# A GNN layer and a mixture of experts: all eight experts over every row, or each row sent to its two

## The chip, the cores and the metric

The kernel runs on one core of a Trainium2 chip. The metric is the device time of one execution in microseconds (us), without a profiler. The profile and the trace are of another execution, taken with the hardware profiler, and have a span of their own. A core has five engines that run side by side: PE (TensorE, matmuls), DVE (VectorE), ACT (ScalarE), POOL (GpSimd) and SP (SyncE, which issues DMAs). They wait for each other through semaphores.

## The reference, cut to what matters

```python
x, src, dst = ...          # x: 12500 x 256 f32; 200000 edges; dst is sorted, int(12500 * u**2)
h = layernorm(x)           # no gain or bias
agg = segment_sum(h[src], dst, 12500)
z = relu(((1 + eps) * h + agg) @ gW1 + gb1) @ gW2 + gb2
y = x + relu(layernorm(z + h) * ggamma + gbeta)
xn = layernorm(y) * fgamma + fbeta
top_w, top_e = top_k(xn @ fWr + fbr, 2)          # 8 experts
w = softmax(top_w)
for each row: out = y + sum over its two experts e of w_e * (gelu(xn @ fW1[e] + fb1[e]) @ fW2[e] + fb2[e])
# fW1[e]: 256 x 512, fW2[e]: 512 x 256
```

As `dst` is a squared random number, edges crowd at the low rows: the first window of 128 rows has many times the edges of the last.

## The kernel before, in words

The rows are padded to 12800, 100 windows of 128 rows. **A first block** (lines up to 380) normalises all rows and writes them into a table in HBM, `normed_rows`, as two f16 parts of 256 (high and low, 1 KB a row). It also works out, for each window, at which edge tile (128 edges) it begins and how many batches of U = 6 tiles it has.

**The second block** walks 25 steps of four windows. Step b takes one window from each quarter of the rows, so that each step has some 8 to 16 batches, and only the last has 34. There are 317 batches in all. For each, POOL copies 6 columns of row numbers (`idx_now`, L530) and issues six indirect DMAs (L534), each of which gathers 128 rows of the table into one of the G = 4 places of `ring`. DVE builds a 128x768 0/1 matrix (`onehot`, L1008), and PE sums the rows into the window's accumulator with six matmuls (L564). POOL waits at L528 until PE has freed a place.

Then for the step's four windows: z = h + agg (DVE L1040, L1044), turned on PE (L601), two GNN products (L616, L627), the residual (L1049, L1056), three layernorms (DVE L1066 to L1084, ACT L860), the router's product (L650), the two largest of eight (DVE L1127 to L1143) and the gates (L1152 to L1163).

**The experts** run one step behind. A body of the loop holds in its slots the 32 pieces of the FFN of step b-1 and, spread between them, the GNN part of step b. All eight experts run over all 512 rows: 32 `expert_in` (six matmuls of 512 columns, L684), gelu on ACT (twice, L878), the low part on DVE (L1191), 32 `expert_out` (12 matmuls of 256 columns, L697), and `y += wf * psum` on DVE (L1199), where `wf` is zero for the six experts that a row has not chosen. The expert weights are split into f16 parts during the first step.

The order on every engine is that in which the code is written; the slots only say between which pieces a part is put. PE, DVE, ACT and POOL each walk their own copy of the list.

```python
for i, (at, most) in enumerate(PARTS):      # PE: the sums of the next step's first window, in parts
    if n == at and not last:
        ...
PARTS = ((12, 2), (14, 1), (16, 1), (18, 1), (20, 1), (22, 1), (25, 1), (28, None))
```

Of the kernel before, what the change touches and what calls it, by code (L numbers as in the profile page):

```python
# [9 lines left out]
P = 128  # L23
D, KD = 256, 2
# [7 lines left out]
TC = 13  # L32
TPAD = TC * P

NOWHERE = ROWS
U = 6
DIV_BITS = 12
DIV_MUL = (1 << DIV_BITS) // U + 1
assert all(n * DIV_MUL >> DIV_BITS == n // U for n in range(TILES + U + 1))
G = 4  # L40
TCOLS = TILES + U + 1
# [5 lines left out]
ZN = 8  # L47
LAG = 5
NE = E * KH

PARTS = ((12, 2), (14, 1), (16, 1), (18, 1), (20, 1), (22, 1), (25, 1), (28, None))
RSQRT_SEED = float(0x5F3759DF)

# [30 lines left out]
def gnn_moe_kernel(nc, x, src_cols, dst_cols, dst_rows, gW1, gb1, gW2, gb2, geps, ggamma, gbeta,  # L84
                   fgamma, fbeta, fWr, fbr, fW1, fb1, fW2, fb2, out):
    table = nc.dram_tensor("normed_rows", (ROWS, 2 * D), F16, kind="Internal").ap()
    with ExitStack() as ctx:
# [8 lines left out]
        src_idx = sb("src_idx", [P, TCOLS], I32)  # L96
# [3 lines left out]
        lo_row = sb("lo_row", [1, 128], I32)  # L100
        nb_row = sb("nb_row", [1, 128], I32)
        rounds = sb("rounds", [1, 8], I32)
# [3 lines left out]
        iota8 = sb("iota8", [P, 8])  # L106
        zeros16 = sb("zeros16", [P, 512], F16)
# [4 lines left out]
        fgs, fbs = sb("fgs", [P, KD]), sb("fbs", [P, KD])  # L112
        fWrs, fbrs = sb("fWrs", [P, KD, E]), sb("fbrs", [P, E])
        fb1s = sb("fb1s", [P, E * KH])
        fb2s = sb("fb2s", [E, D])
        small = sb("small", [P, 5, 2 * CH])
        iota_k = sb("iota_k", [P, 2, P])

# [3 lines left out]


        with ExitStack() as first:
# [9 lines left out]
            rows_i = fsb("rows_i", [P, TC, P], I32)  # L134
            tmin, tmax = fsb("tmin", [P, TC]), fsb("tmax", [P, TC])
            base_end = fsb("base_end", [P, WINDOWS])
            tnum_i = fsb("tnum_i", [P, TC], I32)
            tnum = fsb("tnum", [P, 2, TC])
            base_i = fsb("base_i", [P, WINDOWS], I32)
            iota_i = fsb("iota_i", [P, P], I32)  # L140
            m1 = fsb("m1", [P, TC, WINDOWS])
            m2 = fsb("m2", [P, TC, WINDOWS])
# [3 lines left out]
            row_f = fsb("row_f", [1, 2, WINDOWS])  # L146
            total = fsb("total", [1, 1])
# [10 lines left out]
            ident_ready = first.enter_context(nc.semaphore("ident_ready"))  # L158
            act_chain = first.enter_context(nc.semaphore("act_chain0"))
# [4 lines left out]
            @block.sync  # L164
            def _(sp):
                for u in range(XB):
                    sp.dma_start(xin[u][:], x_chunk[u]).then_inc(x_in[u], 16)
                for dst, source in ((rows_i[:], dst_rows.rearrange("(c p) e -> p c e", p=P)), (dst_i[:], dst_cols),
                                    (src_idx[:], src_cols)):
                    sp.dma_start(dst, source).then_inc(edges_in, 16)  # L170
                for c in range(CHUNKS):
                    if c + XB < CHUNKS:
                        sp.wait_ge(x_free, 1)
                        sp.sem_inc(x_free, -1)
                        sp.dma_start(xin[c % XB][:], x_chunk[c + XB]).then_inc(x_in[c % XB], 16)
                    sp.wait_ge(pair_ready, 1)
                    sp.sem_inc(pair_ready, -1)
                    sp.dma_start(table_chunk[c], pair[c % 2][:]).then_inc(pair_out[c % 2], 16)

# [8 lines left out]
            def _(pool):  # L188
                pool.memset(ident[:], 0.0).then_inc(pool_chain, 1)
                pool.wait_ge(pool_chain, 1)  # L190
                pool.sem_inc(pool_chain, -1)
                pool.affine_select(out=ident[:], in_=ident[:], compare_op=ALU.not_equal, fill=1.0, base=0,
                                   pattern=[[-1, P]], channel_multiplier=1).then_inc(ident_ready, 1)
                pool.iota(tnum_i[:], pattern=[[P, TC]], base=0, channel_multiplier=1)
                pool.iota(base_i[:], pattern=[[-P, STEPS], [STEPS * P, WPS]], base=(STEPS - 1) * P,
                          channel_multiplier=0)
                pool.iota(iota_i[:], pattern=[[1, P]], base=0, channel_multiplier=0)
                pool.memset(zeros16[:], 0.0)
                pool.memset(lo_row[:], 0)
                pool.memset(nb_row[:], 1 << 20).then_inc(pool_const, 1)  # L200
# [15 lines left out]
            def _(act):  # L216
                with nc.allow_non_contiguous_dma(reason="small constants, once"):
# [5 lines left out]
                        (fgs[:], fgamma.rearrange("(k p) -> p k", p=P)), (fbs[:], fbeta.rearrange("(k p) -> p k", p=P)),  # L223
                        (fWrs[:], fWr.rearrange("(k p) e -> p k e", p=P)), (fbrs[:], fbr.partition_broadcast(P)),
                        (fb1s[:], fb1.rearrange("e (j p) -> p (e j)", p=P)), (fb2s[:], fb2),
# [36 lines left out]
            def _(dve):  # L262
                def moments(c0, u):
# [6 lines left out]
                    dve.wait_ge(chain, 1)  # L270
                    dve.sem_inc(chain, -1)
# [3 lines left out]
                    dve.wait_ge(chain, 1)  # L275
                    dve.sem_inc(chain, -1)
# [8 lines left out]
                    dve.wait_ge(chain, 1)  # L285
                    dve.sem_inc(chain, -1)
# [6 lines left out]
                dve.wait_ge(edges_in, 48)  # L293
# [4 lines left out]
                dve.tensor_copy(iota8[:], iota_i[:, 0:8])  # L298

                dve.tensor_scalar(tnum[:, 0, :], tnum_i[:], 1.0, None, ALU.add)  # L300
                dve.tensor_scalar(tnum[:, 1, :], tnum_i[:], -1.0, float(TILES), ALU.mult, ALU.add)
                dve.tensor_reduce(tmin[:], rows_i[:], AX_X, ALU.min)
                dve.tensor_reduce(tmax[:], rows_i[:], AX_X, ALU.max).then_inc(chain, 1)
                dve.wait_ge(chain, 1)
                dve.sem_inc(chain, -1)

                def over_k(a):
                    return a.unsqueeze(2).broadcast_to([P, TC, WINDOWS])

                def over_t(a):  # L310
                    return a.unsqueeze(1).broadcast_to([P, TC, WINDOWS])

# [3 lines left out]
                dve.wait_ge(chain, 1)  # L316
                dve.sem_inc(chain, -1)
                dve.tensor_tensor(m1[:], m1[:], m2[:], ALU.mult).then_inc(chain, 1)
                dve.wait_ge(chain, 1)
                dve.sem_inc(chain, -1)  # L320
                for n in range(2):
                    dve.tensor_tensor(m2[:], m1[:], over_k(tnum[:, n, :]), ALU.mult).then_inc(chain, 1)
                    dve.wait_ge(chain, 1)
                    dve.sem_inc(chain, -1)
                    dve.tensor_reduce(ends[:, n, :], m2[:].rearrange("p c k -> p k c"), AX_X, ALU.max).then_inc(chain, 1)
                    dve.wait_ge(chain, 1)
                    dve.sem_inc(chain, -1)
# [5 lines left out]
                dve.wait_ge(chain, 1)  # L333
                dve.sem_inc(chain, -1)
                dve.tensor_scalar(lo_k[0:WINDOWS, :], ends_k[0:WINDOWS, 1:2], -1.0, float(TILES),
                                  ALU.mult, ALU.add).then_inc(chain, 1)
                dve.wait_ge(chain, 1)
                dve.sem_inc(chain, -1)
                dve.tensor_scalar(lo_k[0:WINDOWS, :], lo_k[0:WINDOWS, :], float(TILES - 1), None, ALU.min).then_inc(chain, 1)
                dve.wait_ge(chain, 1)  # L340
                dve.sem_inc(chain, -1)
                dve.tensor_tensor(nt_k[0:WINDOWS, :], ends_k[0:WINDOWS, 0:1], lo_k[0:WINDOWS, :],
                                  ALU.subtract).then_inc(chain, 1)
                dve.wait_ge(chain, 1)
                dve.sem_inc(chain, -1)
                dve.tensor_scalar(nt_k[0:WINDOWS, :], nt_k[0:WINDOWS, :], 1.0, float(U - 1),
                                  ALU.max, ALU.add).then_inc(chain, 1)
                dve.wait_ge(chain, 1)
                dve.sem_inc(chain, -1)
# [3 lines left out]
                dve.tensor_copy(lo_row[:, 0:WINDOWS], psum[0:1, 1, 0:WINDOWS])  # L353
                dve.tensor_scalar(nb_row[:, 0:WINDOWS], psum[0:1, 1, P:P + WINDOWS], float(DIV_MUL), None,
                                  ALU.mult).then_inc(chain, 1)
                dve.wait_ge(chain, 1)
                dve.sem_inc(chain, -1)
                dve.tensor_scalar(nb_row[:, 0:WINDOWS], nb_row[:, 0:WINDOWS], DIV_BITS, None,
                                  ALU.logical_shift_right).then_inc(chain, 1)
                dve.wait_ge(chain, 1)  # L360
                dve.sem_inc(chain, -1)
                dve.tensor_copy(row_f[:, 0, :], nb_row[:, 0:WINDOWS]).then_inc(chain, 1)
                dve.wait_ge(chain, 1)
                dve.sem_inc(chain, -1)
                dve.tensor_reduce(total[:], row_f[:, 0, :], AX_X, ALU.add).then_inc(chain, 1)
                dve.wait_ge(chain, 1)
                dve.sem_inc(chain, -1)
                dve.tensor_scalar(rounds[:, 0:1], total[:], float(G - 1), None, ALU.add).then_inc(chain, 1)
                dve.wait_ge(chain, 1)
                dve.sem_inc(chain, -1)  # L370
                dve.tensor_scalar(rounds[:, 1:2], rounds[:, 0:1], G.bit_length() - 1, None,
                                  ALU.logical_shift_right).then_inc(chain, 1)
                dve.wait_ge(chain, 1)
                dve.sem_inc(chain, -1)
# [17 lines left out]

# [3 lines left out]
        w1hi, w1lo = sb("w1hi", [P, E, KD, H], F16), sb("w1lo", [P, E, KD, H], F16)  # L396
        w2hi, w2lo = sb("w2hi", [P, E, KH, D], F16), sb("w2lo", [P, E, KH, D], F16)
        b2s = sb("b2s", [E, D])
# [6 lines left out]
        t = sb("t", [P, WPS, D])  # L405
        bstats = sb("bstats", [P, WPS, 6])
# [3 lines left out]
        xThi = [sb(f"xThi{s}", [P, KD, WPS * P], F16) for s in range(2)]  # L410
        xTlo = [sb(f"xTlo{s}", [P, KD, WPS * P], F16) for s in range(2)]
# [7 lines left out]
        wsel = sb("wsel", [P, WPS, E])  # L419
        wf = [sb(f"wf{s}", [P, WPS, E]) for s in range(2)]  # L420
        wfT = xT32[0:E, 0, :]
        y = [sb(f"y{s}", [P, WPS, D]) for s in range(2)]
        g32 = sb("g32", [P, 4, WPS * P])
        hid_hi = [sb(f"hid_hi{s}", [P, KH, WPS * P], F16) for s in range(2)]
# [6 lines left out]
        def f1(c):  # L431
            return psum[:, 2 + c % 2, :]
# [953 lines left out]
```

## Time and profile before

| | |
|---|---|
| median of 3 runs, no profiler | 3614.79 us (3614.36 to 3615.37) |
| the profiled execution: span | 4460.6 us, 71888 instructions |
| its mean granted TensorE clock | 0.878 of full |
| PE busy | 3289.1 us (74%), 18723 instructions |
| DVE busy | 2022.5 us (45%) |
| ACT busy | 1472.6 us (33%) |
| POOL busy | 2079.4 us (47%), 2263 instructions |

The span runs from the first to the last instruction of the core. The profiled execution is 846 us longer than the median of the runs: it is one execution with the profiler on. Busy times of PE are modelled, since matmuls are pipelined. The time between two starts says more than the length of one.

### The profile page before, as it was taken

Reading aid. Unit: us, or ns where it says so; the run is one execution under the profiler, and the core shown is the slowest. Engines: PE = TensorE matmul, PEld = TensorE weight load, DVE = VectorE, ACT = ScalarE, POOL = GpSimd, SP = SyncE. Lnnn points to the kernel's source line nnn. Section 1 sums busy time; section 2 is a strip of 40 time slices with the busy share of each in tenths; the row PEclk is TensorE's granted clock in tenths of the full one; section 3 lists DMA queues with packets and bytes.
Section 4 is the critical chain, followed back from the end, with each engine's and each line's share of the span. In section 5 each row is a group of like instructions: output and inputs, shape, how many; then the busy total and the mean of one; then the engine's idle time right before and its main releaser. Section 6 shows DMA issues by size and latency. Waiting matters only on the chain. (4 is left out here: it accounts for less than half of the span.)

```text
span 4460.6 us, 71888 instructions
## 1 busy us (share of the span) xinstructions
PE 3289.1 (74%) x18723; PEld 1977.7 (44%) x18724; DVE 2022.5 (45%) x5139; ACT 1472.6 (33%) x2454; POOL 2079.4 (47%) x2263
## 2 busy tenths in 40 slices
PE   0258878877877867888787878778777787674479
PEld 0024445444544544444454544445444444342256
DVE  7534445444534534544443454444443453442144
ACT  5323234333423423333332332333332332221144
POOL 3662533344354343444534535445445655757710
PEclk9869889889989989988898898888888998886699
DMA  7531221122122122122212212212222322323310
GB/s 224 178 94 32 76 62 46 51 63 66 51 76 70 50 67 60 58 60 69 70 54 74 76 47 80 69 54 80 72 59 75 89 66 78 90 69 89 92 29 10
DMA packets 159733, 320.85 MB, mean 72 GB/s; under 512 B 37728, under 2 KB 95592, under 8 KB 159336
## 3 DMA queue, kind: packets, MB, share of 16 engines
q0 software_dynamic: 92160, 251.78, 19.7%
q10 hardware_dynamic: 39288, 35.57, 2.7%
q1 hardware_dynamic: 27888, 28.68, 2.0%
q8 instruction: 192, 3.15, 0.3%
q14 instruction: 205, 1.68, 0.1%
HBM read 289.68 MB, written 26.21 MB: 71 GB/s over the span
## 5 line engine op out<-in xcount | busy, mean ns | idle before, releaser
L534 POOL DMA_INDIRECT ring<-normed_rows,idx_now x1920 | 1949.8, 1016 | 740.5 <-issue 530.7
L878 ACT ACTIVATE g<-psum,fb1s 128x512 f32<-128x512 f32 x800 | 549.2, 686 | 2444.0 <-ACTq L873 1192.4
L697 PE MATMUL psum<-w2hi,hid_hi 128*128 128x256 f16 x3200 | 918.0, 287 | 220.7 <-PEq L692 130.2
L1199 DVE SCALAR_TENSOR_TENSOR y<-psum,wf,y 128x256 f32<-128x256 f32 x800 | 385.3, 482 | 1316.5 <-DVEq L1196 1158.6
L697 PE MATMUL psum<-w2lo,hid_hi 128*128 128x256 f16 x3200 | 919.4, 287 | 66.8 <-issue 66.2
L697 PE MATMUL psum<-w2hi,hid_lo 128*128 128x256 f16 x3200 | 919.5, 287 | 58.0 <-issue 56.3
L684 PE MATMUL psum<-xThi,w1hi 128*128 128x512 f16 x1600 | 651.5, 407 | 234.7 <-PEq L680 82.7
L1191 DVE TENSOR_TENSOR hid_lo<-g,hid_hi 128x512 f16<-128x512 f32 x800 | 549.1, 686 | 441.1 <-DVEq L1190 307.1
L530 POOL COPY idx_now<-src_idx 128x6 int32 x320 | 76.9, 240 | 1366.8 <-POOLq L528 1365.0
L564 PE MATMUL psum<-ring,onehot 128*128 x1902 | 516.9, 413 | 251.1 <-PEq L560 154.0
L684 PE MATMUL psum<-xThi,w1lo 128*128 128x512 f16 x1600 | 651.6, 407 | 12.0 <-issue 11.5
L684 PE MATMUL psum<-xTlo,w1hi 128*128 128x512 f16 x1600 | 648.4, 405 | 7.5 <-issue 7.4
L878 ACT ACTIVATE hid_hi<-psum,fb1s 128x512 f16<-128x512 f32 x800 | 543.3, 679 | 0.0
L697 PEld LDWEIGHTS psum<-w2hi,hid_hi 128*128 128x128 f16 x3200 | 327.3, 102 | 394.4 <-issue 292.7
L697 PEld LDWEIGHTS psum<-w2lo,hid_hi 128*128 128x128 f16 x3200 | 327.1, 102 | 198.1 <-issue 95.0
L564 PEld LDWEIGHTS psum<-ring,onehot 128*128 x1902 | 188.0, 102 | 506.8 <-issue 351.6
L1008 DVE TENSOR_TENSOR onehot<-iota_k,dst_f 128x768 f32 x317 | 293.8, 958 | 221.0 <-DVEq L1005 145.6
L697 PEld LDWEIGHTS psum<-w2hi,hid_lo 128*128 128x128 f16 x3200 | 328.6, 103 | 130.6 <-issue 78.8
L684 PEld LDWEIGHTS psum<-xThi,w1hi 128*128 128x128 f16 x1600 | 166.3, 104 | 415.1 <-issue 311.4
L684 PEld LDWEIGHTS psum<-xTlo,w1hi 128*128 128x128 f16 x1600 | 165.2, 103 | 233.8 <-issue 70.0
L684 PEld LDWEIGHTS psum<-xThi,w1lo 128*128 128x128 f16 x1600 | 163.2, 102 | 145.9 <-issue 47.0
L601 PE MATMUL psum<-ident,z 128*128 128x128 f32 x200 | 46.6, 356 | 117.3 <-PEq L598 93.8
(125 smaller groups left out, 2263.4 us busy)
## 6 DMA issues: line engine op xcount, KB each, us to landing
ring<-normed_rows,idx_now POOLq DMA_INDIRECT x1920
xin<-in_x SPq DMA_DIRECT2D x10, 1280.0 KB, 9.4
normed_rows<-pair SPq DMA_DIRECT2D x10, 1280.0 KB
xw<-in_x ACTq DMA_DIRECT2D x25, 512.0 KB
out<-y ACTq DMA_DIRECT2D x25, 512.0 KB
g<-in_ffn_W ACTq DMA_DIRECT2D x16, 512.0 KB
rows_i<-in_dst_rows SPq DMA_DIRECT2D x1, 832.0 KB, 14.2
dst_i<-in_dst_cols SPq DMA_DIRECT2D x1, 785.0 KB, 11.9
```

The costliest lines, as they stand in the source:

```text
L530: pool.tensor_copy(idx_now[:, g, :], src_idx[:, bass.ds(at, U)]).then_inc(pool_step, 1)
L534: pool.indirect_dma_start(ring[:, (g * U + j) * 2 * D:(g * U + j + 1) * 2 * D], None, table, bass.IndirectOffsetOnAxis(ap=idx_now[:, g, j: ...
L564: ins = pe.matmul(agg(bank), onehot[:, bass.ds(at + j * P, P)], ring[:, bass.ds(row + j * 2 * D, 2 * D)], start=False, stop=False)
L601: ins = pe.transpose(bank[:, k * D + i * P:k * D + (i + 1) * P], z[:, 2 * p + i, k * P:(k + 1) * P], ident[:])
L684: ins = pe.matmul(f1(c), w[:, e, k, c * P:(c + 1) * P], v[s][:, k, :], start=(n == 0), stop=(n == 3 * KD - 1))
L697: ins = pe.matmul(f2(tb), v[e % 2][:, k, cols], w[:, e, k, :], start=(n == 0), stop=(n == 3 * KH - 1))
L878: ins = act.activation(dst, f1(c), ACT.Gelu, bias=fb1s[:, e * KH + c:e * KH + c + 1], scale=1.0 / WSCALE)
L1008: dve.tensor_tensor(onehot[:, bass.ds(to, U * P)].rearrange("p (t e) -> p t e", t=U), iota_k[:, half, :].unsqueeze(1).broadcast_to([P, U, P]),
L1191: dve.tensor_tensor(hid_lo[e % 2][:, c, :], g32[:, c, :], hid_hi[e % 2][:, c, :], ALU.subtract).then_inc(lo_ready, 1)
L1199: ins = dve.scalar_tensor_tensor(out=y[s][:, tb, :], in0=f2(tb), scalar=wf[s][:, tb, e:e + 1], in1=y[s][:, tb, :], op0=ALU.mult, op1=ALU.add)
```

## The change

**Windows are walked in order**, from window 99 down to 0, four neighbours to a step. A batch begins at a multiple of six edge tiles, so that neighbouring windows can share one: the last batch of a window stays in its place (`held`) and the next window sums it again with its own `onehot`. From the edge list there are 262 batches to gather in place of 317, but they lie unevenly: 4 to 8 a step up to the fifteenth, then 8, 9, 10, 11, 11, 12, 14, 17, 22 and at last 52. POOL gathers whole rounds of four batches (24 indirect DMAs, L608): 66 rounds, 1584 DMAs. Six fall before step 4 and 25 on steps 4 to 17 (one to three a step); steps 18 to 25 have 3, 3, 3, 3, 4, 5, 8 and 6.

**Each row goes to its two experts only.** In place of `wf`, the routing works out for each row and choice a place in a second HBM tensor, `routed_rows` (the rank comes from prefix-sum matmuls on PE, `rank_rows`). POOL scatters 512 rows of 1088 B there, twice (`send`, L614). ACT loads tiles of 128 routed rows of one expert, PE turns one (`turn_tile`) and runs 24 matmuls of 128 columns (`expert_in`, L829) and 13 of 256 (`expert_out`, L841 and L846), with weight addresses out of a register. DVE finds out which expert has a full tile by some 18 operations on one partition (`pick_tiles`). A finished tile goes back to `out` by an indirect DMA that adds to what stands there (`add_tile`, L620), and POOL waits for its landing before the next. y itself is stored to `out` before.

A body runs eight such tiles (from the third body on), at its places 3m+1, 3m+3 and 3m+8 of 32 (turn, first product, second). After the last body stand 23 more. Expert weights are split in bodies 1 and 2.

**Other:** SP fetches the row numbers by a small DMA in place of POOL's copy. 23 x 128 rows of padding are written to `routed_rows` at the start, and POOL waits for them (`pad_in`) before its first gather. The first block's index work is on fewer elements.

```diff
-TC = 13
 U = 6
 G = 4
+BEHIND = 2
+TB = -(-TILES // U)
+NT = 8
+TAIL = 23
+FFN_FROM = 3
...
         @block.gpsimd
         def _(pool):
-            pool.wait_ge(edges_in, 48)
...
-                    pool.wait_ge(batch_used, 1)
-                    pool.sem_inc(batch_used, -1)
-                    at = pool.snap(tile, min_val=0, max_val=TCOLS - U)
-                    pool.tensor_copy(idx_now[:, g, :], src_idx[:, bass.ds(at, U)]).then_inc(pool_step, 1)
...
+            pool.wait_ge(pad_in, 16)
+
+            def gather_rounds(b):
+                pool.reg_load(n_before, rounds[0:1, bass.ds(b, 1)])
+                n = pool.snap(n_before, min_val=0, max_val=1 << 20)
+                with pool.If(n > 0):
+                    with pool.Fori(0, n):
+                        for g in range(G):
+                            pool.wait_ge(idx_in[g], 16)
+                            pool.sem_inc(idx_in[g], -16)
+                            for j in range(U):
+                                pool.indirect_dma_start(
+                                    ring[:, (g * U + j) * 2 * D:(g * U + j + 1) * 2 * D], None, table,
...
+            def send(n):
+                i, j = n // 2, n % 2
+                pool.indirect_dma_start(xs, bass.IndirectOffsetOnAxis(ap=pos[:, j, i:i + 1], axis=0),
+                                        rows[:, i, :], None).then_inc(sent, 16)
+
+            def add_tile(q):
+                pool.wait_ge(ys_ready, 1)
+                pool.sem_inc(ys_ready, -1)
+                pool.indirect_dma_start(out, bass.IndirectOffsetOnAxis(ap=node[:, q:q + 1], axis=0),
+                                        ys[:, q, :], None, compute_op=ALU.add).then_inc(added, 16)
+
+            def tile_added(tiles_so_far):
+                pool.wait_ge(added, tiles_so_far * 16)
+                pool.sem_inc(ys_free, 1)
+
+            def rows_and_tiles(b):
+                for n in range(2 * WPS):
+                    add_tile(n)
+                    if n == 0:
+                        pool.wait_ge(pos_ready, 1)
+                        pool.sem_inc(pos_ready, -1)
+                    send(n)
+                    tile_added((b - FFN_FROM - 1) * NT + (n + 1))
+
...
+            with pool.Fori(FFN_FROM + 1, STEPS + 1) as b:
+                gather_rounds(b)
+                rows_and_tiles(b)
+            for m in range(NT + TAIL):
+                add_tile(m % NT)
+                tile_added((STEPS - FFN_FROM) * NT + m + 1)
...
-            def expert_in(e, c, s):
-
-                if e == 0 and c == 0:
-                    pe.wait_ge(xlo_ready, 2)
-                    pe.sem_inc(xlo_ready, -2)
...
+            def turn_tile(m):
+                pe.wait_ge(tile_dma[m % NT], 16)
+                pe.sem_inc(tile_dma[m % NT], -16)
                 for k in range(KD):
-                    for w, v in ((w1hi, xThi), (w1lo, xThi), (w1hi, xTlo)):
-                        ins = pe.matmul(f1(c), w[:, e, k, c * P:(c + 1) * P], v[s][:, k, :],
...
+            def expert_in(m):
+                pe.reg_load(expert, tab[0:1, 1, m:m + 1])
+                at = pe.snap(pe.snap(expert, min_val=0, max_val=E - 1) * (KD * H))
...
+                            ins = pe.matmul(f1(m)[:, c * P:(c + 1) * P], w[:, bass.ds(at + (k * H + c * P), P)],
+                                            v[:, k * P:(k + 1) * P], start=(n == 0), stop=(n == 3 * KD - 1))
...
+                turn_tile(0)
+                for m in range(TAIL):
+                    expert_in(m)
+                    if m + 1 < TAIL:
+                        turn_tile(m + 1)
+                    if m > 0:
+                        expert_out(m - 1)
+                expert_out(TAIL - 1)
```

How the order moves is best seen on two engines. On POOL, this stands before for each batch of its one loop (the first row is the wait for a free place; `ring` is what the gather fills):

```order
L529 ISA
L530 COPY idx_now<-src_idx 128x6
L534 DMA ring<-normed_rows,idx_now 128x512 x6
L537 ISA
L521 COMPARE_AND_BRANCH
```

And this is what POOL has for one step of the changed kernel, its loop of 22 steps (the pair of L620 and L614 with its wait stands eight times; three are shown):

```order
L600 TENSOR_LOAD rounds
L602 COMPARE_AND_BRANCH
L603 UNCONDITIONAL_BRANCH
L608 DMA ring<-normed_rows,idx_now 128x512 x24
L603 REGISTER_ALU
L603 COMPARE_AND_BRANCH
L602 UNCONDITIONAL_BRANCH
L620 DMA out<-ys,node 12800x256
L614 DMA routed_rows<-rows,pos 106368x272
L624 ISA
L620 DMA out<-ys,node 12800x256
L614 DMA routed_rows<-rows,pos 106368x272
```

The gathers of a step no longer follow those of the step before: between them stand eight adds, eight sends and eight waits for an add's landing.

On PE, these rows are the experts of a body before (slots 2 and 3, with the turning of z between them):

```order
L684 MATMUL psum<-xThi,w1hi 128x512
L684 MATMUL psum<-xThi,w1lo 128x512
L684 MATMUL psum<-xTlo,w1hi 128x512
L684 MATMUL psum<-xThi,w1hi 128x512
L684 MATMUL psum<-xThi,w1lo 128x512
L684 MATMUL psum<-xTlo,w1hi 128x512
L601 MATMUL psum<-ident,z 128x128 x4
```

And these stand there in a body of the changed kernel, the start of one `expert_in` (24 such matmuls in all) behind the sums of a window:

```order
L821 TENSOR_LOAD tab
L829 ISA
L829 MATMUL psum<-xhi,w1hi 128x128
L829 REGISTER_ALU
L829 MATMUL psum<-xhi,w1lo 128x128
L829 MATMUL psum<-xlo,w1hi 128x128
L829 ISA
L829 MATMUL psum<-xhi,w1hi 128x128
L829 REGISTER_ALU
```

The columns of a matmul go from 512 to 128, a register is loaded with the tile's expert, and register work stands between the matmuls.

## Rows read from the trace of the kernel before

**Rows 1.** The page's busy times (share of the span), x instructions.

```profile
PE 3289.1 (74%) x18723; PEld 1977.7 (44%) x18724; DVE 2022.5 (45%) x5139; ACT 1472.6 (33%) x2454; POOL 2079.4 (47%) x2263
```

**Rows 2.** Windows, the POOL-heavy stretch: PE, PEld, DVE, ACT, POOL; clock third from last.

```profile
4000.00:4200.00 200.00, 98.41 (x430) 46.90 (x428) 50.34 (x102) 25.03 (x42) 143.28 (x161) 0.68 0.32 91
```

**Rows 3.** Timeline of PE: start, length, line, operation, [idle before and its releaser].

```profile
2003.84 0.38 PE L684 MATMUL psum<-xTlo,w1hi 128*128 128x512 f16 x1
2004.06 0.27 PE L697 MATMUL psum<-w2hi,hid_hi 128*128 128x256 f16 x1
2004.16 0.27 PE L697 MATMUL psum<-w2lo,hid_hi 128*128 128x256 f16 x1
```

**Rows 4.** The same timeline, at the lower clock and with stalls.

```profile
2030.67 0.42 PE L697 MATMUL psum<-w2hi,hid_lo 128*128 128x256 f16 x1
2030.88 0.42 PE L697 MATMUL psum<-w2hi,hid_hi 128*128 128x256 f16 x1
...
2120.95 0.37 PE L697 MATMUL psum<-w2hi,hid_lo 128*128 128x256 f16 x1 [1.06 <-issue]
```

**Rows 5.** The costliest groups: line, engine, operation, count | busy, mean ns | idle before.

```profile
L534 POOL DMA_INDIRECT ring<-normed_rows,idx_now x1920 | 1949.8, 1016 | 740.5 <-issue 530.7
L1191 DVE TENSOR_TENSOR hid_lo<-g,hid_hi 128x512 f16<-128x512 f32 x800 | 549.1, 686 | 441.1 <-DVEq L1190 307.1
L1008 DVE TENSOR_TENSOR onehot<-iota_k,dst_f 128x768 f32 x317 | 293.8, 958 | 221.0 <-DVEq L1005 145.6
```

**Rows 6.** What POOL waits for: total us, times, longest.

```profile
POOL idx_now L530 <- POOLq L528: 1365.0, 126, 47.7
```

**Rows 7.** Timeline of POOL at the start of a batch.

```profile
3423.35 0.19 POOL L530 COPY idx_now<-src_idx 128x6 int32 x1 [23.66 <-POOLq L528]
3424.33 0.97 POOL L534 DMA_INDIRECT ring<-normed_rows,idx_now  x1 [0.79 <-POOLq L532]
3425.60 0.94 POOL L534 DMA_INDIRECT ring<-normed_rows,idx_now  x1 [0.30 <-issue]
```

**Rows 8.** Timeline: a batch's last gather or what follows it, and the first sum.

```profile
159.31 1.89 POOL L534 DMA_INDIRECT ring<-normed_rows,idx_now  x1 [0.30 <-issue]
165.00 0.59 PE L564 MATMUL psum<-ring,onehot 128*128 x1 [13.57 <-issue]
...
169.95 0.43 POOL L530 COPY idx_now<-src_idx 128x6 int32 x1
172.28 0.59 PE L564 MATMUL psum<-ring,onehot 128*128 x1 [4.56 <-PEq L560]
```

**Rows 9.** DMA issues: KB each, median us to landing.

```profile
xin<-in_x SPq DMA_DIRECT2D x10, 1280.0 KB, 9.4
```

**Rows 10.** Timeline of DVE and ACT: three layernorms, from first to last operation.

```profile
265.98 1.40 DVE L1066 BATCH_NORM_STATS2 bstats<-r 128x6 f32<-128x256 f32 x4
293.22 0.16 DVE L79 SCALAR_TENSOR_TENSOR small<-small 128x4 f32<-128x4 f32 x1
293.53 0.16 DVE L1084 SCALAR_TENSOR_TENSOR small<-bmv,small 128x4 f32<-128x4 f32 x1
293.82 2.08 ACT L860 ACTIVATE r<-t,small 128x256 f32<-128x256 f32 x4 [6.41 <-ACTq L858]
```

**Rows 11.** Timeline of DVE: routing, its first and last operations, and gates.

```profile
2201.33 0.19 DVE L1127 TENSOR_TENSOR logit<-psum,fbrs 128x32 f32<-128x32 f32 x1 [4.92 <-DVEq L1126]
2203.14 0.18 DVE L1143 CAST top_f<-top_i 128x32 f32<-128x32 uint32 x1
```

**Rows 12.** Timeline of PE and POOL: a body's start, the first gather.

```profile
305.21 1.07 PE L650 MATMUL psum<-fWrs,xT 128*128 128x8 f32 x5
...
152.29 1.42 POOL L534 DMA_INDIRECT ring<-normed_rows,idx_now  x1 [0.89 <-POOLq L532]
```

**Rows 13.** Groups: the sums and a GNN product.

```profile
L564 PE MATMUL psum<-ring,onehot 128*128 x1902 | 516.9, 413 | 251.1 <-PEq L560 154.0
L616 PE MATMUL psum<-zT,gW1s 128*128 128x256 f32 x400 | 100.5, 395 | 4.0 <-issue 2.5 <-PEq L611 1.5
```

More of the change, by code:

```diff
@@ L360, in _ @@
[L360 to L374, printed above, removed]
+                W1 = slice(1, WINDOWS)
+                lo, hi, keep, new, tmp0 = (row_f[:, n, 0:WINDOWS] for n in range(5))
+                dve.tensor_copy(lo, psum[0:1, 1, 0:WINDOWS])
@@ new lines, in _ @@
+                dve.tensor_copy(new, psum[0:1, 1, P:P + WINDOWS])
+                dve.memset(keep, 0.0).then_inc(chain, 1)
+                settle()
+                dve.scalar_tensor_tensor(out=hi, in0=lo, scalar=-1.0, in1=new, op0=ALU.add, op1=ALU.add)
+                dve.tensor_scalar(tmp0, new, 1.0, None, ALU.is_gt).then_inc(chain, 1)
+                settle()
+                dve.tensor_tensor(keep[:, W1], hi[:, W1], lo[:, 0:WINDOWS - 1], ALU.is_equal).then_inc(chain, 1)
+                settle()
@@ L543, in _ @@
+            for g in range(G - BEHIND):
+                fetch(g)
+            sp.sem_inc(batch_used, BEHIND - 1)
             with sp.Fori(0, n_rounds) as n:
@@ L948, in body @@
                         gate_tanh()
-                    if n == 6 and not first:
-                        store_y(b - 2, 1 - s)
+                    if not prepares(b):
+                        tiles(n)
                     if n == 2:
@@ L974, in ffn_only @@
[L974 to L986 removed]
+                        copy_xT(1, mB, mB_free)
@@ L988, in _ @@
+            steps(act, first_step, body, tail)
         @block.vector
         def _(dve):
-            place, tile = dve.alloc_register("place"), dve.alloc_register("tile")
-            dve.reg_mov(place, 0)
-            left, now = dve.alloc_register("left"), dve.alloc_register("now")
-            def open_window(k, half):
-                dve.reg_load(tile, lo_row[0:1, bass.ds(k, 1)])
-                dve.reg_load(left, nb_row[0:1, bass.ds(k, 1)])
-                dve.tensor_scalar(iota_k[:, half, :], iota16[:], base[:, bass.ds(k, 1)], None, ALU.add).then_inc(chain, 1)
+            spare, tile, left, now = (dve.alloc_register(n) for n in ("spare", "tile", "left", "now"))
@@ L1262, in first_step, with body @@
                 add_z(1)
-                split_xT(0, 0)
-                split_xT(1, 0)
+                affine_rows()
                 onehots(6, 0)
-            def experts(n, s, first):
-                if not (first and n < LAG):
-                    e, tb, before = second_product(n)
-                    add_y(e, tb, 1 - s if before else s)
-                if n < NE:
-                    rest_of_gelu(n // KH, n % KH)
-            def body(b, s, first, last):
-                for n in range(NE):
-                    experts(n, s, first)
+            def body(b, s):
+                last = is_last(b)
+                for n in range(SLOTS):
                     if n == 0:
@@ L1279, in body @@
                     if n == 1:
-                        gates(s)
+                        choose()
+                        gates()
+                    if n == 2:
+                        places()
+                    if prepares(b):
+                        prepare(b, n)
+                    else:
+                        tiles(n)
                     if n == 2:
```

1114 lines of the change are left out of this document (673 added, 441 removed).

## The prediction

> **What bounds the kernel now.** I read the page's busy times first: PE is busy 74% of the span, every other engine under half [rows 1]. Then PE's timeline, for what an expert matmul costs: starts stand 0.22 us apart for 512 columns and 0.10 to 0.11 for 256 [rows 3]. A body has 192 of the first and 384 of the second: 192 x 0.2155 + 384 x 0.109 = 83 us of dense expert work. What else PE does in a body is some 30 us: about 12 batches of six sums, 32 GNN products at 0.4 us [rows 13], turning and routing. So PE needs about 113 us a body. With the 3615 us run less 305 us to the first body [rows 12], some 330 for the POOL-heavy step and 100 for the end, 23 bodies have 125 us each. PE is nearly the bound, in the run without profiler. In the profiled execution bodies take 145 to 178 us: PE stands still for reasons that the profile puts down to issue, and for stretches matmuls of 256 columns start 0.21 us apart, at the lower clock [rows 4]. That explains the 846 us between the span and the median. Last, the waits: POOL waits 1365 us for PE to free ring places [rows 6], so POOL is not the bound, except in the last dense step, where it is busy 143 of 200 us and PE half [rows 2].
>
> My sum therefore isn't made by scaling the span. It takes durations on POOL, DVE and ACT, which bound the changed kernel, and sets the result beside the median.
>
> **What the change does to PE.** A routed tile has 24 matmuls of 128 columns, 13 of 256 and two transposes. At no more than 0.109 each that is 4.25 us, so eight tiles cost 34 us in place of 83. PE needs about 64 us a body, and the dense work is no longer what sets the end. The question is what comes next.
>
> **POOL: gathers.** A gather has a mean of 1.016 us over 1920 [rows 5] and 0.30 of issue behind it [rows 7]: 1.32. A round of 24 costs 31.6 us; a copy of indices and its wait, 1 us a batch [rows 7], are gone. 66 rounds are 2086 us.
>
> **POOL: adds and sends.** No row shows an add that accumulates in HBM, nor a wait for one. From below, a pair is two issues back to back: 2 x 1.3 = 2.6 us. For the handoff I have the gather's: the last issue ends at 161.20 and PE reads at 165.00, 3.8 us; another ends at 169.95 (the next copy starts) and is read at 172.28, 2.3 us [rows 8]. From far above, 1.25 + 9.4 us for the landing of 1280 KB [rows 9], but a tile has 128 KB; I bound a pair by 7. I take 1.25 for the add and about 3 for its landing, under which the send is hidden: 4.2 us. Eight pairs are 34 us (21 to 56).
>
> The rule nearest to this is in the Trainium skill, "DMA: Bandwidth & Descriptors", section "Anatomy of one DMA — SWDGE (gpsimd) path": about 2.0 us fixed a DMA, most of it until the last byte is confirmed landed, with HBM the heaviest target. By its figure a pair would be an estimated 3.25 us, eight pairs 26 us, and my sum some 120 us lower; the trace's two handoffs are 2.3 and 3.8 us into SBUF [rows 8], so I don't go below them.
>
> **DVE, ACT and PE in turn: an early body.** With five to eight batches a step, POOL has 34 + one to three rounds, 66 to 129 us, mean (25 rounds over 14 steps) 90. But the chain through one step's rows is longer. On DVE, three layernorms from 265.98 to 293.69 and the apply on ACT 2.1 [rows 10], with handoffs 32.6 us. Routing: 2.0 us for the two largest [rows 11], the same again for gates, 3 for ranks from PE, 1.6 for places: 8.6. `pick_tiles`: 18 small dependent operations at 0.31, their distance in rows 10: 5.6. `onehot`: four held and 6.3 new at 0.92, with loading and `iota_k` about 1.8 a window: 16.7. z and residual, 16 operations of 0.42 to 0.69 us: 8. Eight tiles at 0.69 + 0.45 on DVE, 9, and 7 of waits for gelu. GNN products that nothing covers, 32 x 0.4 [rows 13] with copies: 15. Sum 103. To that come about 7 us for the ring: the next step's gathers stand behind 34 us of pairs, which start at slot 4 when the places are known, while PE wants them from slot 12, some 25 us later. I take 110, bounds 98 (pairs short, ring never late) and 130 (PE at half clock). Before, in the dense body, all of this but the ring lay beside 83 us of experts.
>
> **The sum.** First gather about 160 us (152 before [rows 12]; the index work is shorter, the pad rows are queued behind the table's stores). Seven batches 55 us to 215, the first step's layernorm and turn 42: body 1 at 257, 48 us sooner than before, as the first step has fewer batches. Bodies 1 to 3 (weights, few tiles) 95 + 95 + 105: 552. Bodies 4 to 16, 13 x 110: 1982; to slot 4 of body 17, 25: 2007. From here POOL is the bound, as its steps cost 34 + 95 or more: 29 rounds for steps 18 to 24 are 916, seven times eight pairs 238: 3161. Eight pairs and the six rounds of the last step, 224: 3385. Then the last step's sums, GNN and layernorms, 72: 3457; the last body's routing and eight tiles, 62: 3519; `pick_tiles` and the first load, 12: 3531. The 23 last tiles go one behind another through ACT, DVE and PE: turn 0.3, high and low parts 1.2, first product 2.6, gelu in two passes and its low part 2.7 (bounds 5 and 8, as pieces of neighbours overlap or not): 6 us each, 138: 3669. The last add and landing, 8: 3677. I say **3680 us**, 1.8% above the median. The gain of the dense work, some 50 us a body, is given up by the chain and by POOL: early bodies get 15 us shorter (125 to 110), 13 x 15 = 195 with 70 at the start, while the eight late steps, crowded by walking the windows in order, cost 1378 us on POOL in place of some 900 spread (eight bodies of 113).
>
> **Rivals.**
> *Quick adds (faster).* If landings take 1.3 us, all hidden under the send, pairs are 2.6 and eight are 21 us: 13 less on eight late steps, 104; the ring is never late, a body is 98: 13 x 12 = 156. 3680 - 260 = **3420**. For: only a gather into SBUF was seen at 2.3; against: even that is above 1.3.
>
> *The issue gap is the profiler's (faster).* The run without profiler was 846 us shorter, and PE's issue stalls went with it. If POOL's 0.30 us between gathers [rows 7] go as well, 35 late rounds x 24 x 0.30 = 252 and some 40 early: **3390**. Against: the gaps are alike each time, unlike PE's.
>
> *Cold clock (slower).* Where PE was busy 98 of 200 us and waited for POOL, its granted clock was 0.68 [rows 2], between the two levels of 1.2 and 2.4 GHz. The changed PE is busy about 64 of 110. At half clock its part of the chain doubles, a body is 130 (13 x 20 = 260) and a last tile takes 2 us more (46): **about 4000**. The Trainium skill, "TensorE: Matmul & The Clock Gate", section "HAM oscillation — how this bites in real kernels", has short bursts between waits fall back to the low clock; the clock of 0.68 in that stretch agrees.
>
> *Slow adds (slower).* An accumulate reads what it adds to. At 7 us a pair, eight late steps cost 22 more each (180), the early bodies wait for the ring, 15 to 20 more (230), the last tiles keep one add behind another, 2 us: **about 4140**. It decides the sign even at 4.2; from about 3.7 us a pair and 106 a body the two kernels would be level.
>
> **How the numbers follow.** The likeliest case 0.42 (its own range 3560 to 3830, which is on both sides: 0.05 of it is faster, 0.04 level), quick adds 0.20, no gap 0.17, cold clock 0.11, slow adds 0.08, 0.02 for what I don't see. Faster by over 0.2% (about what a measurement of this kernel can tell from no change), below 3608: 0.20 + 0.17 + 0.05 = 0.42. Within: 0.04. Slower: 0.54. The range from 3340 to 4040 takes in the first four cases and leaves out slow adds, what exceeds the cold clock, and gains of both faster cases together.
>
> **What would show it.** In the profile after: POOL busy with gathers and adds without a wait for the ring from about 2000 us on; eight pairs about 34 us from first add to last wait; bodies near 110 us while steps have one or two rounds, with DVE or its handoffs at their ends; the 23 last tiles about 6 us apart. Wrong would make it: a body of 85 or 140, pairs under 3 or over 5 us, a gather whose price isn't 1.3, a clock under 0.7 in the early bodies.

## The result, and the profile after

The changed kernel takes 3810.05 us (median of 4 runs, 3800.57 to 3812.07), the kernel before 3614.57 in the same comparison: a ratio of 1.054 (95% interval 1.053 to 1.056), slower by 195 us. Foretold were 3680 and slower: the direction held, the size was a third of what came. The profiled execution has a span of 3808.2 us, as long as the runs, unlike the 4460.6 of before.

The page's busy times, to be held against [rows 1], and three of its groups (line, engine, operation, count | busy us, mean ns | idle before):

```profile
PE 2010.7 (53%) x12149; PEld 1297.0 (34%) x12150; DVE 1475.9 (39%) x4499; ACT 983.1 (26%) x2429; POOL 2178.9 (57%) x2020
...
L608 POOL DMA_INDIRECT ring<-normed_rows,idx_now x1584 | 1583.6, 1000 | 994.3 <-POOLq L606 513.7
...
L620 POOL DMA_INDIRECT out<-ys,node x207 | 337.7, 1631 | 418.7 <-POOLq L619 377.4
...
L614 POOL DMA_INDIRECT routed_rows<-rows,pos x200 | 204.6, 1023 | 126.4 <-POOLq L619 65.8
```

PE's work fell from 3289 to 2011 us, as it should, and no engine is busy 60% of the span. The starts of bodies 1, 4, 12, 17 and of the last one in the timeline of PE [rows 12 has body 1 of before] give the times by stage:

```profile
251.84 3.56 PE L794 MATMUL psum<-fWrs,xT 128*128 128x8 f32 x16 [1.28 <-PEq L791]
506.48 1.83 PE L794 MATMUL psum<-fWrs,xT 128*128 128x8 f32 x14 [1.25 <-PEq L791]
1345.83 1.96 PE L794 MATMUL psum<-fWrs,xT 128*128 128x8 f32 x16 [1.14 <-PEq L791]
1992.38 1.98 PE L794 MATMUL psum<-fWrs,xT 128*128 128x8 f32 x10 [4.39 <-PEq L791]
3584.20 2.06 PE L794 MATMUL psum<-fWrs,xT 128*128 128x8 f32 x9 [5.39 <-PEq L791]
```

Bodies 4 to 16 take (1992.4 - 506.5) / 13 = 114 us in the mean. That hides two kinds. Bodies 4 to 11, in which POOL gathers one or two rounds (13 in eight bodies), take 105 in the mean; bodies 12 to 16, with two or three rounds (11 in five), take 129. Here is one of the latter, first on POOL: the pairs of a step, and the gathers behind them.

```profile
1764.59 1.62 POOL L620 DMA_INDIRECT out<-ys,node  x1 [0.30 <-issue]
1766.51 1.00 POOL L614 DMA_INDIRECT routed_rows<-rows,pos  x1 [0.30 <-issue]
1769.35 1.59 POOL L620 DMA_INDIRECT out<-ys,node  x1 [1.84 <-POOLq L619]
...
1800.39 0.98 POOL L614 DMA_INDIRECT routed_rows<-rows,pos  x1 [0.30 <-issue]
1804.18 0.99 POOL L608 DMA_INDIRECT ring<-normed_rows,idx_now  x1 [2.82 <-POOLq L606]
...
1849.82 0.95 POOL L608 DMA_INDIRECT ring<-normed_rows,idx_now  x1 [0.30 <-issue]
1873.12 0.94 POOL L608 DMA_INDIRECT ring<-normed_rows,idx_now  x1 [22.35 <-POOLq L606]
```

The eight pairs run from 1764.59 to 1804.18, 39.6 us. One pair is 4.76: an add of 1.62, a send under its landing, and 1.84 us of wait that is left. The same stretch in the timelines of PE and of DVE:

```profile
1789.98 1.45 PE L703 MATMUL psum<-ring,onehot 128*128 x6 [0.36 <-PEq L699]
1814.07 2.72 PE L703 MATMUL psum<-ring,onehot 128*128 x6 [22.64 <-PEq L699]
1821.56 2.72 PE L703 MATMUL psum<-ring,onehot 128*128 x6 [4.77 <-PEq L699]
```

```profile
1795.27 0.69 DVE L1460 TENSOR_TENSOR hid_lo<-g,hid_hi 128x512 f16<-128x512 f32 x1 [0.26 <-DVEq L1459]
1825.37 0.42 DVE L1455 TENSOR_TENSOR xlo<-psum,xhi 128x256 f16<-128x256 f32 x1 [29.40 <-DVEq L1454]
1825.71 0.16 DVE L54 TENSOR_SCALAR small<-bmv 128x4 f32<-128x4 f32 x1
```

These are to be read together. PE has used up the ring at 1791 and waits at slot 12 for a batch that POOL issues only behind its pairs; the batch lands at 1814. The next tile's turning stands behind that sum and the next one (1821.56) in PE's order. DVE's `xlo` waits for the turning, and behind `xlo` in DVE's order stand the layernorms (L54), which wait for nothing. So the longest chain of the body stands still for 29 us. Later in the body POOL waits 22 us for the ring in its turn, at 1850. (L606 waits for the row numbers, which SP fetches only when PE has freed a place, so this is a wait for the ring.) The waits of 1029 to 2027 us (us in total, times, longest) sum it up, POOL's, PE's and DVE's:

```profile
POOL ring L608 <- POOLq L606: 174.9, 31, 29.9
```

```profile
PE psum L703 <- PEq L699: 153.1, 37, 24.3
```

```profile
DVE xlo L1455 <- DVEq L1454: 155.4, 23, 30.9
```

From the first pair of step 17 at 2027.53 to the last gather's end at 3527.47 the late steps take 1500 us: 1178 in the eight stretches of gathers and 322 in eight times eight pairs, 40.3 each. The last step's 144 gathers go through in 180.7, 1.255 each, so free gathers would take 840 x 1.255 = 1054 and 123 us of the 1178 are waits, for the ring above all: 106 us is POOL's wait at L606 in these steps.

```profile
POOL ring L608 <- POOLq L606: 106.0, 31, 21.5
```

### The profile page after: what moved, and what is told of

It reads as the page before. It is cut to its first block and busy times, and to the rows that moved or that the text cites. A ratio compares the mean times of both kernels' runs of the same rounds, so it can differ in the third digit from the quotient of the medians.

```text
span 3808.2 us, 62691 instructions
## 1 busy us (share of the span) xinstructions
PE 2010.7 (53%) x12149; PEld 1297.0 (34%) x12150; DVE 1475.9 (39%) x4499; ACT 983.1 (26%) x2429; POOL 2178.9 (57%) x2020
## 5 line engine op out<-in xcount | busy, mean ns | idle before, releaser
L608 POOL DMA_INDIRECT ring<-normed_rows,idx_now x1584 | 1583.6, 1000 | 994.3 <-POOLq L606 513.7
L620 POOL DMA_INDIRECT out<-ys,node x207 | 337.7, 1631 | 418.7 <-POOLq L619 377.4
L829 PE MATMUL psum<-xhi,w1hi 128*128 128x128 f16 x1656 | 403.0, 252 | 239.1 <-PEq L824 237.7
L1037 ACT ACTIVATE g<-psum,fb1s 128x128 f32<-128x128 f32 x828 | 238.0, 368 | 925.0 <-ACTq L1035 923.5
L829 PE MATMUL psum<-xlo,w1hi 128*128 128x128 f16 x1656 | 397.8, 249 | 0.0
L829 PE MATMUL psum<-xhi,w1lo 128*128 128x128 f16 x1656 | 394.2, 246 | 0.9
L1460 DVE TENSOR_TENSOR hid_lo<-g,hid_hi 128x512 f16<-128x512 f32 x207 | 143.7, 694 | 449.6 <-DVEq L1459 448.8
L829 PEld LDWEIGHTS psum<-xhi,w1hi 128*128 x1656 | 181.8, 110 | 299.5 <-issue 280.5
L614 POOL DMA_INDIRECT routed_rows<-rows,pos x200 | 204.6, 1023 | 126.4 <-POOLq L619 65.8
L846 PE MATMUL psum<-w2hi,hid_hi 128*128 x828 | 252.4, 305 | 1.5 <-PEq L843 0.7
L846 PE MATMUL psum<-w2lo,hid_hi 128*128 x828 | 251.2, 303 | 0.0
L846 PE MATMUL psum<-w2hi,hid_lo 128*128 x828 | 249.5, 301 | 0.0
L829 PEld LDWEIGHTS psum<-xhi,w1lo 128*128 x1656 | 181.9, 110 | 10.6 <-issue 2.0
L829 PEld LDWEIGHTS psum<-xlo,w1hi 128*128 x1656 | 185.3, 112 | 0.0
```

Source lines behind the costliest of these rows:

```text
L608: pool.indirect_dma_start(ring[:, (g * U + j) * 2 * D:(g * U + j + 1) * 2 * D], None, table, bass.IndirectOffsetOnAxis(ap=idx_now[:, g, j: ...
L614: pool.indirect_dma_start(xs, bass.IndirectOffsetOnAxis(ap=pos[:, j, i:i + 1], axis=0), rows[:, i, :], None).then_inc(sent, 16)
L620: pool.indirect_dma_start(out, bass.IndirectOffsetOnAxis(ap=node[:, q:q + 1], axis=0), ys[:, q, :], None, compute_op=ALU.add).then_inc(add ...
L829: ins = pe.matmul(f1(m)[:, c * P:(c + 1) * P], w[:, bass.ds(at + (k * H + c * P), P)], v[:, k * P:(k + 1) * P], start=(n == 0), stop=(n == ...
L846: ins = pe.matmul(f2, v[m % 2][:, k * P:(k + 1) * P], w[:, bass.ds(at + k * D, D)], start=False, stop=(k == KH - 1 and v is hid_lo))
L1037: ins = act.activation(g32[m % 2][:, c * P:(c + 1) * P], f1(m)[:, c * P:(c + 1) * P], ACT.Gelu, bias=fb1s[:, bass.ds(at + c, 1)], scale=1. ...
```

## The experiments

**Theory A:** POOL's adds, each waited for, stand between the gathers of one step and the next. As the ring is only four batches deep, PE stands still until the gathers land, and DVE behind PE by program order. **Theory B:** the middle bodies are long because of PE's lower clock (0.761 in the mean; before, 0.878 in the profiled execution and 0.95 to 0.96 in runs of 3607 to 3619 us) and its work in the chain with ACT and DVE.

**1. No adds in the loop.** In each pair this stands in place of the add and its wait (the 31 adds behind the loop stay):

```diff
-                    add_tile(n)
+                    pool.wait_ge(ys_ready, 1)
+                    pool.sem_inc(ys_ready, -1)
+                    pool.sem_inc(ys_free, 1)
...
-                    tile_added((b - FFN_FROM - 1) * NT + (n + 1))
```

> The adds of finished tiles are left out in the loop of 22 steps, with the wait for their landing (the sends and the 31 adds after the loop stay), so that part of the expert sum is missing in out. Theory A (POOL's eight adds and their waits stand between the gathers of one step and the next, and PE, then DVE behind it, stand still until the gathers land): a step's pairs fall from 40 to some 11 us; the eight late steps give 8 x 29 = 232 us, and the middle bodies of two rounds fall from 130 to about 105, some 200 more: 3350 to 3430. Theory B (the middle bodies are long because of PE's clock and the chain through PE, ACT and DVE): only the late steps give, about 3570.

Measured: 3417.36 us (3416.75 to 3417.97), a ratio to the kernel before of 0.946 (0.944 to 0.948): 393 us less than the changed kernel. PE's wait for gathers in the same stretch:

```profile
PE psum L704 <- PEq L700: 68.5, 48, 6.0
```

It was 153, with a longest of 24.3. Body 17 starts at 1792.35 in place of 1992.38, so 200 us of the gain come before it and 193 behind. Theory A holds. Behind body 17 the pairs fall from 322 to 86 us, and POOL's waits for ring places take 43 of that back (166 us in place of 123). The gathers themselves are no faster without adds (the last step's 144 take 180.5 us, 180.7 with them), so the adds' traffic is not what slows them. Adds that are issued and not waited for weren't tried. Without adds, and with a part of its result missing, this kernel is faster than the one before.

**2. Late sums.** The waiting sums are moved behind most tiles of the body:

```diff
-PARTS = ((12, 2), (15, 2), (18, 2), (21, 3), (24, 4), (28, None))
+PARTS = ((20, 4), (22, 2), (24, 4), (28, None))
```

> The sums of the next step's first window are put at slots 20 to 28 in place of 12 to 28, so that the tiles and the layernorms of the body stand ahead of PE's wait for the gathers. Theory A: the still stand of 23 to 29 us at slot 12 is covered, bodies of two rounds fall from 130 to 110 or 115: about 3600 to 3680. Theory B: nothing is gained, and the sums end later: 3800 to 3850.

Measured: 3749.98 us, ratio 1.038 (1.037 to 1.040): 60 less, outside both forecasts, on theory A's side. Between 1029 and 2027 us, DVE's wait behind the turning was 155.4 in the changed kernel, with a longest of 30.9. Here it is

```profile
DVE xlo L1455 <- DVEq L1454: 33.6, 18, 2.5
```

The stall of 29 us is covered, and yet bodies 12 to 16 take 118 us in place of 129, 11 less. POOL's own work there is an estimated 106 us a body (11 rounds of 24 gathers at 1.255 us and five times 40 us of pairs, over five bodies), so no more than 23 of the 129 could be won by moving the wait. 49 of the 60 us are won before body 17, and the late steps hardly gain.

**3. High parts only.** The tiles' products with the low f16 parts are dropped:

```diff
-                        for w, v in ((w1hi, xhi), (w1lo, xhi), (w1hi, xlo)):
+                        for w, v in ((w1hi, xhi),):
...
-                    for v, w in ((hid_hi, w2hi), (hid_hi, w2lo), (hid_lo, w2hi)):
+                    for v, w in ((hid_hi, w2hi),):
```

> The products with the low f16 parts are left out of the tiles (8 in place of 24 matmuls in the first product, 5 in place of 13 in the second), so out is less exact. PE has some 2.6 us less per tile, 21 a body, and 60 in the 23 last tiles. Theory A: in the bodies PE's work is beside the wait for gathers; the last tiles give 40 to 60 and the bodies up to 40: 3710 to 3770. Theory B: 13 to 20 middle bodies give 15 to 20 each besides: about 3450 to 3500.

Measured: 3727.81 us, ratio 1.032 (1.030 to 1.034), 82 less, in A's range. Its granted clock fell further, to 0.664, and it became faster all the same:

```profile
core 0: 3726.8 us, clock 0.664
```

The window of 1029 to 1992 us in the changed kernel and here (PE, PEld, DVE, ACT, POOL busy; then the clock, DMA share, GB/s):

```profile
1029.00:1992.00 963.00, 583.88 (x3674) 393.20 (x3674) 409.23 (x1304) 281.51 (x722) 554.89 (x508) 0.77 0.35 89
1029.00:1992.00 963.00, 488.62 (x2170) 281.85 (x2168) 411.75 (x1310) 284.68 (x729) 565.15 (x519) 0.67 0.36 91
```

PE has 3674 matmuls there in the changed kernel and 2170 here, and the bodies are 2 to 3 us shorter (bodies 4 to 11 102, bodies 12 to 16 127). What PE no longer does it mostly waits: its waits for gathers between 1029 and 2027 us grow from 153.1 to 172.5 us. Of the 82 us, 11 are won before body 4, 30 in bodies 4 to 16, 17 from there to the last body, and 23 in it and the last tiles, where 40 to 60 were foretold. The tiles' work on PE isn't what bounds a body, and with the lower clock beside it the bodies are no longer than before; so theory B falls as it stands. The clock was not changed by itself, so what a full clock would give isn't shown. The Trainium skill, "TensorE: Matmul & The Clock Gate", section "HAM oscillation — how this bites in real kernels", has bursts between waits fall back to the low clock. The trace agrees: the granted clock is 0.77 and 0.67 in these two rows, between the levels of 1.2 and 2.4 GHz, with waits of up to 24 and 25 us in PE's work.

**4. A ring of 32 tiles.** Eight places of four tiles in place of four of six:

```diff
-U = 6
-G = 4
+U = 4
+G = 8
...
-PARTS = ((12, 2), (15, 2), (18, 2), (21, 3), (24, 4), (28, None))
+PARTS = ((12, 3), (15, 3), (18, 3), (21, 4), (24, 6), (28, None))
```

> Batches of four tiles and eight places: the ring holds 32 tiles in place of 24, and rounds are of 32 gathers. Theory A: POOL can be a third further ahead when the adds begin, so the wait at slot 12 shrinks by up to 10 us a body: 3650 to 3720. Theory B: no gain, some more onehot operations: 3800 to 3850.

Measured: 3650.52 us, ratio 1.010 (1.009 to 1.012), 160 less; A holds. Bodies 12 to 16 take 114 us in place of 129, bodies 4 to 11 105 as in the changed kernel. But the stall of the middle bodies is only half of the gain: 80 us are won before body 17 and 79 from there to the last body, where POOL's waits beside its free gathers fall from 123 to 61 us. PE's wait for gathers between 1029 and 2027 us was 153.1, with a longest of 24.3, and is

```profile
PE psum L703 <- PEq L699: 100.0, 56, 15.9
```

The edit does more than the forecast took it for. One place always holds the batch that the next window may share, so POOL can be three batches of six ahead of PE in the changed kernel, 18 tiles, and seven of four here, 28. And a batch is complete after four gathers in place of six. The two weren't tried apart.

**5. Spread adds.** Each of the first four adds of a step has two sends under its landing; the other four go between the gathers of the next step's first batch:

```diff
-                    add_tile(n)
...
-                    send(n)
-                    tile_added((b - FFN_FROM - 1) * NT + (n + 1))
+                for n in range(WPS):
+                    add_tile(n)
...
+                    send(2 * n)
+                    send(2 * n + 1)
+                    tile_added((b - FFN_FROM - 1) * NT + (n + 1))
...
+                    if b is not None and j in (1, 2, 4, 5):
+                        tile_added((b - FFN_FROM - 1) * NT + (n + 1))
+                        n += 1
+                        if n < NT:
+                            add_tile(n)
```

> Nothing is left out. Two sends stand under the landing of each of the first four adds of a step, and the other four adds stand between the gathers of the next step's first batch, so that POOL issues something else while they land. Theory A (the waits for landings count, as POOL's order is the path): the 40 us of eight pairs become some 28 to 31, eight late steps give 70 to 95 and the middle ones some 10 each: 3600 to 3690. Rival: what counts is the number of issues, which stays: 3780 to 3820.

Measured: 3711.60 us, ratio 1.026 (1.024 to 1.029). It is 98 less, as the waits count, but 22 short of the range: 44 are won before body 17, and 51 from there to the last body where 70 to 95 were foretold. The issues themselves stay on the path, and a gather covers only 1.25 us of a landing.

**6. Ring of 32 and late sums.** Experiment 4 with

```diff
-PARTS = ((12, 3), (15, 3), (18, 3), (21, 4), (24, 6), (28, None))
+PARTS = ((20, 6), (22, 3), (24, 6), (28, None))
```

> The ring of 32 tiles and the late sums together. If they cover different parts of the wait for gathers, their gains of 160 and 60 add up: 3580 to 3610, level with the kernel before. If they cover the same stand still at slot 12, one is left: 3640 to 3660.

Measured: 3595.93 us, ratio 0.996 (0.994 to 0.997): the gains add up (214), and the kernel is 0.4% faster than the one before. Waits of PE for gathers between 1029 and 2027 us are 71 in place of 153, the longest 4.2:

```profile
PE psum L703 <- PEq L699: 71.2, 48, 4.2
```

**7. All three.** Experiment 6 with the spread adds of 5 (at each gather of the first batch). In the forecast, the first run is experiment 5 and the second experiment 6.

> Ring of 32 tiles, late sums and spread adds, nothing left out. Theory A: what the spread adds give in the first run of this call comes on top of the second: 3430 to 3500, faster than the kernel before by 3 to 5%. Rival (by then DVE's chain of about 100 us a body sets the end, and POOL only in the late steps): some 80 below the second run, 3500 to 3530.

Measured: 3579.79 us, ratio 0.991 (0.989 to 0.993), the fastest kernel here with nothing left out. Both forecasts were too low: only 16 us came on top, and by the profiles nearly all of it behind body 17. The timeline of POOL shows why:

```profile
1681.54 1.61 POOL L620 DMA_INDIRECT out<-ys,node  x1 [0.59 <-issue]
1683.45 0.98 POOL L614 DMA_INDIRECT routed_rows<-rows,pos  x1 [0.30 <-issue]
1684.74 0.96 POOL L614 DMA_INDIRECT routed_rows<-rows,pos  x1 [0.30 <-issue]
1686.27 1.61 POOL L620 DMA_INDIRECT out<-ys,node  x1 [0.58 <-issue]
...
1707.16 1.58 POOL L620 DMA_INDIRECT out<-ys,node  x1 [1.18 <-POOLq L619]
1709.04 1.00 POOL L653 DMA_INDIRECT ring<-normed_rows,idx_now  x1 [0.30 <-issue]
1711.82 1.58 POOL L620 DMA_INDIRECT out<-ys,node  x1 [1.77 <-POOLq L619]
```

An add with two sends takes 4.7 us and one with a gather 4.7 or more, as long as the old pair, for eight of them as before. Sends were under landings already, so only four gathers a step, 5 us, are gained. The middle bodies, whose stall the ring and the late sums had covered, gain nothing: bodies 12 to 16 take 111 us in both kernels.

**8. Ring of 32, late sums and no adds.** The edits of 6 and 1 together.

> The kernel with the ring of 32 and the late sums, with the adds in the loop of steps left out as in the first run (part of the expert sum is missing). If the adds cost there only in the eight late steps, where POOL is the path, 8 x 29 = 230 us go: about 3365. If they still cost in every body, as much as in the changed kernel (393): about 3200.

Measured: 3388.20 us (3379.70 to 3396.69), 208 less than experiment 6 and 23 above the first forecast. Without the adds, the ring and the late sums together give only 29 more (3417 to 3388). So what these two mend is above all the stand still that the adds make. What the adds still cost lies mostly in the late steps: by the profiles 154 us behind body 17 and 62 before it, where bodies 4 to 16 take 101 us in place of 106.

**9. A plain scatter in place of the add.** The row is written over y:

```diff
-                                        ys[:, q, :], None, compute_op=ALU.add).then_inc(added, 16)
+                                        ys[:, q, :], None).then_inc(added, 16)
```

> The changed kernel with its add to out replaced by a plain scatter of the same rows (the tile overwrites y, so the sum is missing); order, waits and bytes stay. If the price of a pair is the landing of any scattered write, pairs stay at 4.5 to 4.8 us and the time at 3770 to 3820. If it is the adding (reading what stands there), the pair falls towards 2.6 to 3.3 and the time to 3450 to 3560.

Measured: 3688.64 us (3685.26 to 3692.01), between the two forecasts: 121 less than the changed kernel. POOL's timeline has the pair:

```profile
1716.41 0.97 POOL L620 DMA_INDIRECT out<-ys,node  x1 [1.25 <-POOLq L619]
1717.68 0.97 POOL L614 DMA_INDIRECT routed_rows<-rows,pos  x1 [0.30 <-issue]
1719.74 0.97 POOL L620 DMA_INDIRECT out<-ys,node  x1 [1.08 <-POOLq L619]
```

It is 3.3 us in place of 4.76. So 1.4 us of a pair are the adding and 0.8 are wait for a landing that any scatter has; the rest are two issues.

## Why the prediction was right in direction and too small

Foretold terms against the trace, in the order of the sum:

| term | foretold | measured |
|---|---|---|
| body 1 starts | 257 | 251.8 |
| bodies 1 to 3 | 295 | 254.6 |
| bodies 4 to 16 | 13 x 110 = 1430 | 1485.9 |
| to the first pair of step 17 | 25 | 35.1 |
| gathers of steps 18 to 25 | 916 + 190 = 1106 | 1178 |
| their eight times eight pairs | 272 | 322 |
| last gather to last body | 72 | 56.7 |
| last body, 23 tiles, end | 220 | 224.0 |

- **Dense work was not worth what it seemed**: right. PE lost 1278 us of busy time, and the time rose.
- **"From here POOL is the bound"**: this is the step that failed. The sum put the eight late steps at 1378 us, with 34 us for eight pairs, 1.32 us for a gather and nothing for a wait for ring places. They take 1500, and these 122 us are nearly all of the missing 131. A gather is cheaper than foretold, 1.255 us, but POOL waits 123 us beside it, so that it comes to 1.40 in the mean: 1178 for 1106. The eight times eight pairs take 322 for 272. The sign that I had named, no wait for the ring from about 2000 us on, didn't come. That the ring makes these waits is shown by experiments 4 and 6: with 32 tiles, in smaller batches, 61 and 32 us are left of them. The start of step 17's pairs is 20 more, and the end gives 11 back.
- **Pairs of 4.2 us**: mis-sized. They take 4.76, 40.3 us for eight with the gap to the next gather, not 34. The landing of 3 us was right (from 1766.21, the first add's end, to the next add at 1769.35: 3.1), but its issue is 1.6 us, not 1.25. The 2.0 us fixed of the Trainium skill, "DMA: Bandwidth & Descriptors", section "Anatomy of one DMA — SWDGE (gpsimd) path", is near the plain scatter of experiment 9 (1717.38, the first add's end, to 1719.74: 2.4 us with the wait's own cost), and not near the add. Quick adds (2.6) and slow adds (7) fall with that.
- **"About 7 us for the ring"**: mis-sized too, but it doesn't show in the total. In the step shown the stall is 23 us at PE and 29 at DVE. I had reckoned that PE wants gathers 25 us behind the pairs' start and that 34 us of pairs leave 9. But the pairs don't start when the places are known, since POOL is still issuing the gathers that stand ahead of them (places at 1757.6, first pair at 1764.6). After them the first batch still has to be issued and to land, another 10 us. And a wait on PE stops DVE's layernorms, which need nothing of PE. Bodies 4 to 16 take 114 us in the mean and 99 without the adds (experiment 1): the adds cost 15 us a body there, not 7. It was luck that this came near the foretold 110: the chain is shorter than the 103 foretold, bodies 4 to 11 take 105 and bodies 12 to 16 129, and bodies 1 to 3 were 40 us shorter than foretold, so that body 17 started at 1992 for 1982 by errors that cancel.
- **A chain of about 103 us a body without stalls**: nearly. Bodies 4 to 16 take 92 to 107 us in experiment 1, 99 in the mean, and 97 to 109 in experiment 8, 101 in the mean, with some short waits for gathers in them. (The sum took 0.92 us for a `onehot` whose row has 0.958 [rows 5], some 0.4 us a body.)
- **The 23 last tiles, 6 us each**: adds 5.7 us apart, held.
- **The issue gap is the profiler's**: no. The gap of 0.30 us stands between gathers as before [rows 7], and the profiled span is that of the runs.
- **Cold clock**: the clock did fall, to 0.761, but bodies 12 to 16, the ones that take 129 us, fall to 103 in experiment 1 at a clock of 0.801, still far from full. In experiment 3, at 0.664 and with less work on PE, bodies 4 to 16 take 112 us in the mean in place of 114.

What walking the windows in order costs by itself, with its crowded late steps, wasn't tried: another order would undo the batches that neighbours share. So how the 195 us against the kernel before divide between that order and the routing of rows isn't shown.

## What to carry to other kernels

When work is taken from the busiest engine, the next bound may be an order, not an engine: here no engine is busy 60%, and the time is set by waits in program order. A wait for a DMA's landing on a queue that also feeds a shallow ring is paid twice, on its own engine and by those whose instructions stand behind the ring; deepen the ring or move the waiting consumer back before shortening the wait. And a mean over unlike steps should be foretold step by step: 105 and 129 average to a figure that neither has.

## What the runs showed of the hardware that was not expected

A scatter of 128 rows of 1 KB that adds to HBM has a mean issue of 1.63 us on POOL against 1.01 for one that writes, and POOL's wait for its landing ends 3.1 us after the issue's end against 2.4. POOL's 1.25 us a gather is the same with and without a deep ring (the last step's 144 in 180.7 us, and 96 in 120.3 in experiment 4), in a span that the profiler didn't lengthen.
